# Two attention layers on one image per core: rebuilt around raw x, one turning matmul and jobs of 256 queries

**Profile.** How to read it: one execution, slowest core, us unless ns; L and a number is a source line. 1 busy time by engine, 2 the same in 40 slices (tenths; PEclk the granted TensorE clock), 3 DMA queues, 4 the chain that set the end, 5 groups by cost and what they waited for, 6 DMA issues and landing times.

```text
span 73.5 us, 1767 instructions; the slowest of 8 cores (70.8 to 73.5 us)
## 1 busy us (share of the span) xinstructions
PE 62.1 (84%) x478; PEld 47.7 (65%) x478; DVE 38.6 (52%) x92; ACT 31.9 (43%) x72; POOL 5.3 (7%) x12
## 2 busy tenths in 40 slices
PE   0036998979999999999999968899999999999910
PEld 0025776945967776876777636779878777677700
DVE  1033478778563465853447499763625658520330
ACT  0600583005555363197495223260843834758310
POOL 5601690000000000000000000000000000000000
PEclk9999999999999999999999999755599999999999
DMA  0972000000000000000000000000000000110011
GB/s 0 184 154 84 0 0 0 0 0 4 0 9 0 0 0 0 0 13 0 0 0 0 9 0 0 0 0 0 0 0 0 9 0 0 18 22 9 0 18 18
DMA packets 1540, 1.01 MB, mean 14 GB/s; under 512 B 1147, under 2 KB 1403, under 8 KB 1532
## 3 DMA queue, kind: packets, MB, share of 16 engines
q10 hardware_dynamic: 256, 0.53, 3.2%
q1 hardware_dynamic: 1276, 0.38, 2.8%
HBM read 0.78 MB, written 0.13 MB: 12 GB/s over the span
## 4 chain that ended last, share of the span: by engine, by line
PE 78%; DVE 7%; issue 5%; DMA 4%; ACT 1%; DVEq 1%; ACTq 0%
PE o_ps L411 25%; PE ring_a L375 18%; PE ring_b L393 12%; PE o_ps L333 5%; PE ring_b L365 4%; DMA x_quarters<-x_quarters_in 4%; PE ring_b L385 3%; PE ring_a L357 3%; DVE mx_part L507 2%; PE ring_a L427 2%; PE ring_a L433 2%; PE ring_a L348 2%; PE o_ps L339 2%; PE ring_a L350 1%; DVE bn_parts L453 1%
## 5 line engine op out<-in xcount | busy, mean ns | idle before, releaser
L507 DVE TENSOR_REDUCE mx_part<-ring_a 128x2 f32<-128x512 f32 x32 | 21.9, 690 | 12.5 <-PE ring_a L375 12.0
L304 ACT ACTIVATE probs<-ring_b 128x512 f32<-128x512 f32 x32 | 18.0, 597 | 10.5 <-PE ring_b L393 10.5
L411 PE MATMUL o_ps<-probs,val 128*64 128x128 f32 x256 | 20.8, 291 | 0.0
L375 PE MATMUL ring_a<-x_st,g_st 128*128 128x256 f32 x64 | 17.9, 379 | 0.9 <-DVE g_st L502 0.3
L411 PEld LDWEIGHTS o_ps<-probs,val 128*64 128x64 f32 x256 | 14.1, 141 | 4.0 <-issue 1.3
L375 PEld LDWEIGHTS ring_a<-x_st,g_st 128*128 128x128 f32 x64 | 12.3, 244 | 4.7 <-issue 4.5
L393 PE MATMUL ring_b<-g_st,x_st 128*128 128x256 f32 x64 | 12.8, 318 | 0.0
L393 PEld LDWEIGHTS ring_b<-g_st,x_st 128*128 128x128 f32 x64 | 10.6, 221 | 0.7 <-issue 0.6
L273 ACT CAST g_st<-ring_a 128x256 fp32r<-128x256 f32 x8 | 3.0, 372 | 6.2 <-PE ring_a L357 6.2
L295 ACT ACTIVATE g_st<-ring_b 1x256 fp32r<-1x256 f32 x8 | 3.0, 372 | 5.1 <-PE ring_b L385 5.0
L339 PE MATMUL o_ps<-bn_row,pack_a 128*128 128x1 f32 x2 | 0.6, 348 | 4.9 <-DVE bn_row L455 4.9
(11 more groups left out here) (43 smaller groups left out, 37.7 us busy)
## 6 DMA issues: line engine op xcount, KB each, us to landing
x_rep<-x_rep_in ACTq DMA_DIRECT2D x1, 384.0 KB, 5.8
pack_a<-pack_a_in ACTq DMA_DIRECT2D x1, 129.5 KB, 3.0
x_quarters<-x_quarters_in SPq DMA_DIRECT2D x1, 128.0 KB, 2.9
out<-out_sb SPq DMA_DIRECT2D x4, 32.0 KB, 1.6
pack_b<-pack_b_in SPq DMA_DIRECT2D x1, 115.6 KB
```

Of the source, the lines that this page charges most:

```text
L304: nc.scalar.activation(probs[j % NP][:, :], bank_b(s)[:, :], ACT.Exp, scale=SCALE[l]).then_inc(b_free, 1)
L375: last = nc.tensor.matmul(bank[:, t * BLOCK:(t + 1) * BLOCK], g_st[l][:, tile(b * BLOCK_TILES + t)], x_st[l][0:ROWS, block_cols(k)], start ...
L411: last = nc.tensor.matmul(o_ps[g % NO][q * VW:(q + 1) * VW, 0:BLOCK // 2], val[l][:, kt, :], probs[O_ORDER.index(s) % NP][:, q0:q0 + BLOCK ...
L507: nc.vector.reduce_max(mx_part[l][:, tiles, k:k + 1], bank[:, :].rearrange("p (t k) -> p t k", k=BLOCK), AX).then_inc(a_free, 1)
```

**Timings so far.**

| | before |
|---|---|
| time, median | 75.23 us |
| span of the profiled execution, slowest core | 73.5 us |
| spans of the cores | 70.8 to 73.5 us |
| TensorE matmul busy | 62.1 us (84%), x478 |
| VectorE busy | 38.6 us (52%), x92 |
| ScalarE busy | 31.9 us (43%), x72 |
| GpSimd busy | 5.3 us (7%), x12 |
| share of the chain that ended last | PE 78%, DVE 7%, issue 5%, DMA 4% |

**Task.**

```python
def layer0(x, gamma, beta, wq, bq, wk, bk, wv, bv, wp, bp):   # x: (8, 32, 32, 32)
    h = group_norm(x, groups=8, eps=1e-3) * gamma + beta      # moments over H, W and 4 channels
    q, k, v = h @ wq + bq, h @ wk + bk, h @ wv + bv
    attn = softmax(q @ k^T * 32 ** -0.5)                      # 1024 x 1024 for each image
    return h + (attn @ v) @ wp + bp

def layer1(x, Wf, bf, Wg, bg, Wh, bh, gamma):                 # Wf, Wg: 32 x 4
    q, k, v = x @ Wf + bf, x @ Wg + bg, x @ Wh + bh
    return gamma * (softmax(q @ k^T) @ v) + x                 # no scale

out = layer1(layer0(x, ...), ...)
```

**Patch.** The input arrives once, four quarters of the image stacked on partitions; R matmuls spread the raw x, split in high and low parts, over three stacks of rows, and layer 0's normalization goes into the weights (t1, U, W) and a scale of the query side (g). Layer 0 keeps raw x as its key side. S slots write two banks of 512 and one reduction takes the negated maximum of all 1,024. T is a matmul of the kept output with `turn_w`, which holds layer 1's projections of keys, queries and values and the tokens; added to `from_x`, the part that comes from x, it gives layer 1's inputs, which K turns. In layer 1 the first four query tiles meet the first four key tiles, then the last four, in jobs of their own, which `u` joins. Value matmuls cover 256 queries and alternate between halves of the output bank by key tile. Each engine counts its progress in one semaphore.

```diff
--- before.py
+++ after.py
...
+JOBS = (
+    (0, (0, 1), ALL), (0, (2, 3), ALL), (0, (4, 5), ALL), (0, (6, 7), ALL),
+    (1, (0, 1), KEYS_A), (1, (2, 3), KEYS_A), (1, (0, 1), KEYS_B), (1, (2, 3), KEYS_B),
+    (1, (4, 5), ALL), (1, (6, 7), ALL))
...
+NP, NO = 6, 2
+NPAIRS = 2
+NX = 2
...
 PE_ORDER = (
+    "Z19 P N R0 R1 R2 R3 Z7 U Z1 W Z2 G0 G1 Z1 V0 V1 S0.0 S0.1 G2 G3 S1.0 S1.1 M0 X0.0 X0.1 S2.0 O0.0 X0.2 O0.1 "
+    "X0.3 S2.1 O0.2 M1 O0.3 S3.0 X1.0 T0 X1.1 S3.1 O1.0 X1.2 O1.1 K0 O1.2 X1.3 M2 O1.3 X2.0 X2.1 T1 O2.0 X2.2 "
+    "O2.1 K1 O2.2 X2.3 M3 S4.0 S5.0 O2.3 X3.0 X3.1 T2 O3.0 X3.2 O3.1 X3.3 K2 O3.2 M4 O3.3 M5 X4.0 T3 X4.1 O4.0 "
+    "X5.0 K3 O4.1 X5.1 S6.0 T4 O5.0 S7.0 O5.1 M6 S8.0 T5 X6.0 X6.1 S8.1 O6.0 M7 O6.1 M8 X7.0 T6 X7.1 S9.0 O7.0 "
+    "X8.0 O7.1 X8.1 S9.1 T7 O8.0 X8.2 O8.1 X8.3 O8.2 M9 O8.3 X9.0 X9.1 T8 O9.0 X9.2 O9.1 X9.3 O9.2 O9.3 T9 "
 ).split()
...
+ACT_ORDER = (
+    "h p r0 r1 r2 r3 w g0 g1 v0 v1 g2 g3 m0 x0.0 x0.1 x0.2 x0.3 m1 o0 x1.0 x1.1 x1.2 k0 x1.3 m2 o1 x2.0 x2.1 x2.2 "
+    "k1 x2.3 m3 o2 x3.0 x3.1 x3.2 x3.3 k2 m4 o3 m5 x4.0 x4.1 x5.0 k3 o4 x5.1 a6 o5 m6 a7 x6.0 x6.1 m7 o6 m8 x7.0 "
+    "x7.1 x8.0 o7 x8.1 x8.2 x8.3 m9 o8 x9.0 x9.1 x9.2 x9.3 o9 "
+).split()
+DVE_ORDER = (
+    "Z bn ag msq nm sq ve t0 t1 G uh ul wl l0 l1 b0 s0.0 s0.1 b1 l2 l3 s1.0 s1.1 s2.0 s2.1 s3.0 e0 f0 h0 d0 y0 "
+    "s3.1 q0 e1 f1 h1 d1 y1 q1 s4.0 s5.0 e2 f2 h2 d2 y2 q2 e3 f3 h3 d3 y3 q3 s6.0 i4 c6 s7.0 c7 s8.0 i5 s8.1 u6 "
+    "e6 w6 s9.0 s9.1 u7 e7 w7 e8 w8 e9 w9 "
+).split()
+POOL_ORDER = (
+    "ones one half strip lo pr rstd turn pad0 tok one1 pad1 ks "
+).split()
+STORED = tuple(int(s[1:]) for s in DVE_ORDER if s[0] == "w" and s[1:].isdigit())
...
+        s_ps = [psum(f"s_ps{i}", 2) for i in range(NPAIRS)]
+        x_ps = [psum(f"x_ps{i}") for i in range(NX)]
+        t_ps = psum("t_ps")
+        o_ps = [psum(f"o_ps{i}") for i in range(8 - 2 * NPAIRS - NX - 1)]
...
+        def single(s):
+            return {"R0": s_ps[0][:, 0:BANK], "R1": s_ps[0][:, BANK:2 * BANK], "R2": s_ps[1][:, 0:BANK],
+                    "R3": s_ps[1][:, BANK:2 * BANK], "P": t_ps[:, :], "N": x_ps[0][:, :], "U": x_ps[1][:, :],
+                    "W": t_ps[:, :], "V0": t_ps[:, :], "V1": o_ps[0][:, :]}[s]
...
+                elif kind == "r":
+                    q.wait_ge(pe_done, pe_at(f"R{j}"))
+                    q.run(nc.scalar.copy, x_st[0:STACK, block_cols(j)],
+                          single(f"R{j}")[0:STACK, 0:BLOCK]).then_inc(act_done, 1)
+                elif kind == "w":
...
+                    at = slice(j * C, (j + 1) * C)
+                    q.run(nc.tensor.matmul, single(s)[0:STACK, 0:BLOCK], strip_r[at, 0:STACK], xq_hi[at, :],
+                          start=True, stop=False)
+                    q.run(nc.tensor.matmul, single(s)[0:STACK, 0:BLOCK], strip_r[at, C:P], xq_lo[at, :],
+                          start=False, stop=True).then_inc(pe_done, 1)
...
+                elif kind == "U":
+                    q.wait_ge(pool_done, pool_at("pr"))
+                    q.wait_ge(act_done, act_at("p"))
+                    q.wait_ge(dve_done, dve_at("t1"))
+                    q.run(nc.tensor.matmul, single(s)[0:ROWS, 0:GCOLS], wt("t1"), wt("pr")[:, 0:GCOLS],
+                          start=True, stop=True).then_inc(pe_done, 1)
...
+                        left, right = qs[0:ROWS1, :], ks[0:ROWS1, :]
+                    for h in range(2):
+                        t = tiles[h] if half_job(j) else tiles[k]
+                        first_key = keys[0] * P + (0 if half_job(j) else h * BANK)
+                        last = q.run(nc.tensor.matmul, s_pair(s)[:, h * BANK:(h + 1) * BANK], left[:, cols(t)],
+                                     right[:, first_key:first_key + BANK], start=True, stop=True)
+                    last.then_inc(pe_done, 1)
                 elif kind == "M":
...
+                    left, right = ((x_st, g_st), (ks, qs))[layer]
+                    for n in range(slot_keys(j)):
+                        t = keys[k * slot_keys(j) + n]
+                        last = q.run(nc.tensor.matmul, bank[:, n * width:(n + 1) * width], left[:, cols(t)],
+                                     right[:, job_cols(j)], start=True, stop=True)
...
+                    for i in range(slot_keys(j)):
+                        t = keys[k * slot_keys(j) + i]
+                        h = t % 2
+                        value = (val0, val1)[layer][:, t, 0:VALS]
+                        last = q.run(nc.tensor.matmul, o_bank(j)[h * VALS:(h + 1) * VALS, 0:width], value,
+                                     probs[n % NP][:, i * width:(i + 1) * width],
+                                     start=t < keys[0] + 2, stop=t > keys[-1] - 2)
+                    last.then_inc(pe_done, 1)
...
+                    else:
+                        q.wait_ge(dve_done, last_turn_read(j - 1))
+                    q.wait_ge(act_done, act_at(f"o{j}"))
+                    width, first = ((TURN, 0), (TURN1, TOK - C))[layer]
+                    g = O_KEPT.index(f"o{j}")
+                    for n in range(len(tiles)):
+                        last = q.run(nc.tensor.matmul, t_ps[:, n * (width + 1):n * (width + 1) + width],
+                                     o_sb[g % NO][:, cols(n)], turn_w[:, first:first + width], start=True, stop=True)
+                    last.then_inc(pe_done, 1)
                 else:
...
+                    q.wait_ge(dve_done, dve_at(f"d{j}"))
+                    q.wait_ge(i_loaded, 16)
+                    for n, t in enumerate(JOBS[j][1]):
+                        last = q.run(nc.tensor.transpose, bank[0:2 * C, cols(n)], tok_st[:, t, :].bitcast(F32),
+                                     ident[:, :])
+                    last.then_inc(pe_done, 1)
...
+                    if kind == "s":
+                        q.wait_ge(pe_done, pe_at("S" + s[1:]))
+                        pair = s_pair("S" + s[1:])
+                        if half_job(j):
+                            to = (neg_max_b if j in FIRST_HALF else neg_max)[:, j, :]
+                            what = pair[:, :].rearrange("p (t k) -> p t k", k=BANK)
+                        else:
+                            to, what = neg_max[:, j, k:k + 1], pair[:, :]
+                        q.run(nc.vector.tensor_reduce, to, what, AX, ALU.max, negate=True).then_inc(dve_done, 1)
+                    elif kind == "c":
+                        q.wait_ge(dve_done, dve_at(f"s{j}.0"))
+                        q.run(nc.vector.tensor_tensor, neg_max[:, j, :], neg_max_b[:, j, :],
+                              neg_max[:, FIRST_HALF[j], :].bitcast(F32), ALU.min).then_inc(dve_done, 1)
...
+                    elif kind == "u":
+                        q.wait_ge(act_done, act_at(f"a{j}"))
+                        q.wait_ge(dve_done, dve_at(f"i{FIRST_HALF[j]}"))
+                        q.wait_ge(pe_done, pe_at(f"T{j}"))
+                        for n, t in enumerate(tiles):
+                            last = q.run(nc.vector.scalar_tensor_tensor, out=o_both[:, t, 0:TURN1],
+                                         in0=o_half[:, t, 0:TURN1], scalar=alpha[:, t:t + 1],
+                                         in1=t_ps[:, n * (TURN1 + 1):n * (TURN1 + 1) + TURN1],
+                                         op0=ALU.mult, op1=ALU.add)
+                        last.then_inc(dve_done, 1)
+                    elif kind == "e":
...
+                    elif kind == "f":
+                        q.wait_ge(dve_done, dve_at(f"e{j}"))
+                        for n, t in enumerate(tiles):
+                            last = q.run(nc.vector.scalar_tensor_tensor, out=kq[:, t, :],
+                                         in0=t_ps[:, n * (TURN + 1):n * (TURN + 1) + KQ], scalar=rec[:, j, n:n + 1],
+                                         in1=from_x[:, t, 0:KQ], op0=ALU.mult, op1=ALU.add)
+                        last.then_inc(dve_done, 1)
+                    elif kind == "h":
+                        q.wait_ge(dve_done, dve_at(f"f{j}"))
+                        q.wait_ge(pool_done, pool_at("tok"))
+                        q.run(nc.vector.tensor_copy, high_parts(tok_st, own), kq[:, own, :].rearrange(
+                            "p t (s c) -> p t s c", s=2)).then_inc(dve_done, 1)
+                    elif kind == "d":
+                        q.wait_ge(dve_done, dve_at(f"h{j}"))
+                        q.run(nc.vector.tensor_tensor, low_parts(tok_st, own),
+                              kq[:, own, :].rearrange("p t (s c) -> p t s c", s=2)[:, :, :, 0:D1],
+                              high_parts(tok_st, own)[:, :, :, 0:D1].bitcast(F32), ALU.subtract).then_inc(dve_done, 1)
+                    elif kind == "y":
+                        q.wait_ge(pool_done, pool_at("pad1"))
+                        for n, t in enumerate(tiles):
+                            at = n * (TURN + 1) + KQ
+                            last = q.run(nc.vector.scalar_tensor_tensor, out=values_and_tokens(val1, t),
```

(281 more changed lines are left out.)

568 lines of the change are left out of this document (253 added, 315 removed), and 11 rows, old and new, of tables (ACT_ORDER, PE_ORDER).

**After the run.** Slower: a run takes 36.6% more time than it did.

The changed kernel takes 103.66 us (median of four, 102.22 to 104.23) against 75.23 us; the ratio is 1.366, 95% interval 1.355 to 1.377. Ratios and intervals use only the executions in the chip's fast state (here two of the four), so dividing the medians gives a slightly different figure. Forecast were 65.5 us. The profiled run took 102.22 us and its slowest core spans 100.6 us.

The account below looks back on a forecast made before the run. TensorE was taken as the bound wherever a layer runs freely. The sum was 75.2 - 4 - 4 - 3 + 2 + 1 = 67.2 us; a possible 1.7 us more made 65.5 us likeliest, between 61.0 and 69.5 us.

Parts of the forecast that it names:

- the attention loop: Score and value matmuls of each layer: about as many columns, 1.26 us a unit before, so little gain or loss.
- the seam between layers: Between layers, 44 to 52 us: projections, fillers and late maxima at clock 0.68, to be hidden by joined projections and half-key starts.
- The opening: Start of kernel: one statistics matmul fewer, raw x split meanwhile; first turned scores near 14.5 us, 4 us gained.
- The reductions: In the opening, two maxima over 1,024 replace three or four reductions of 690 ns; about 1.2 us each.
- The rest of the sum: All terms beside the opening: 4 and 3 us saved, 2 and 1 us added, perhaps 1.7 us more saved.
- matmuls removed: Removed matmuls and fillers, counted as 4 us saved.
- waits: Waits and low clock, counted as 3 us saved.
- extra turns: Four token turns, wider turning matmuls, a third output turn for half jobs and two new vector chains: about 2 us added.
- banks: Banks reused sooner, counted as 1 us added.
- The way to the slower side: 256-column value matmuls overlap too little: 0.3 us more per 32 units; with output-bank stalls 76.5 us; chance of slower 0.05.

**Why the prediction was wrong.**

The main cause is TensorE's clock, which has two levels here: the same four value matmuls take 0.58 us at the upper (2.4 GHz) and 1.05 us at the lower (1.2 GHz). The change narrowed the score matmuls from 128 rows of contraction to 98 in layer 0 and to 32 and 33 in layer 1. With that, cores got the upper level late, near 26 us on one and near 58 us, as layer 0 ended, on another, and lost it for good in layer 1, while TensorE was busy all the time. The changed kernel with only those matmuls filled up with rows of zeros took 69.62 us instead of 103.66 us, and the kernel before with its scores cut to 32 rows took 107.07 us instead of 74.89 us. Taking 30 rows of zeros away from the kernel before, which changes no value, already cost 5 us (80.27 us for 75.36 us).

- **The step that the attention loop neither gains nor loses much, because the columns are about as many: this step failed.** Counted in columns it holds: at the upper level one unit of value matmuls takes 0.58 us for 0.59 us before. But it took for granted that the level stays, and at the lower level the unit takes 1.05 us. The profile before showed both levels (0.68 of full clock from 44 to 52 us), and I read the low one only as a cost of the seam between layers that the change would remove. I never asked what the new shapes would do to the clock. The page "TensorE: Matmul & The Clock Gate" of the Trainium skill, Part 1, tells that the lower level is the default and that activity releases it. The two levels are seen here; but being busy by the profile's count did not release the upper one: the slowest core was busy for 36.74 us of 37 (20 to 57 us) and its value matmuls still took 1.05 us a unit.
- **Each layer has its part.** With rows of zeros added to layer 1's score matmuls alone the changed kernel took 79.73 us, the fall gone and the late rise left; to layer 0's alone 85.93 us, the early rise back and the fall left. The metric is that of the slowest core, so the core that rose last set it: 100.6 us where the others took 84.9 to 86.9.
- **The opening, forecast to save 4 us and bring the first turned scores (the scores with keys on partitions) to 14.5 us: missed.** They begin at 19.1 us, for 18.7 before. The reductions had the size forecast (1,221 ns for about 1.2 us). What I left out is TensorE itself, at the lower level here: 19 fillers (matmuls on zeros that nothing reads) hold it from 1.5 to 5.75 us and 7 more for 1.60 us ahead of the weights, four 512-column score instructions take 2.35 us, part of it waiting for the first reductions to free their banks, and the turn of the maxima stands behind them.
- **The rest of the sum came out in total once the clock held.** Without the opening it forecast 5.7 us saved. In the changed kernel with rows of zeros in both layers, from the first turned scores (18.85 us) to the end of the span (68.0 us) are 49.2 us; before there were 54.8 us (18.7 to 73.5 us): 5.6 us saved. The seam between the layers is hidden (TensorE busy for 19.94 us of the 20 from 38 to 58 us), and the whole is 7.0% faster than before (interval 6.4% to 7.7%). The single terms (matmuls removed, waits, extra turns, banks) were not measured apart, so that they are each right isn't shown.
- **The way to the slower side, wide value matmuls that overlap too little: wrong as well.** Put into the kernel before they took 20.6 us for 20.8, and the whole 74.52 us for 74.89 us. Slower did come, but by another way.

**What to carry to other kernels.**

Before a contraction is made shorter, look at what keeps the clock up: fewer rows saved no time at the upper level (a pair of 512-column matmuls took 0.66 us on 32 rows and 0.47 to 0.66 us on 96), and a kernel made mostly of narrow ones may lose the level. Filling the operands with rows of zeros turned a loss of 37% into a gain of 7%. When TensorE's busy time rises while instructions and columns don't, compare the duration of one unchanged unit along the trace, on every core, before looking for waits.

**What the runs showed of the hardware that was not expected.**

- Thirty rows of zeros were worth 5 us in the kernel before: without them it took 80.27 us for 75.36 us, its slowest core rising to the upper level near 36 us, where the kernel before is at it by 23 us.
- Cores that run one program rise at times that differ by over 30 us when the rows are few enough for the level to be in doubt (98 in layer 0; near 26, 37 and 58 us on three cores of one execution). With 128 rows in layer 0 and 96 or 128 in layer 1, the spans of the profiled execution lay within 2.6 us.
- The mean granted clock can read 1.00 for a whole core at the lower level: the kernel before cut to 32 rows shows 0.995 to 1.000 on all cores, though eight value matmuls take 1.05 us on each of them, for 0.59 us at the upper level.
- Score matmuls on 32 rows took 0.65 to 0.66 us a pair at the upper level in five places of the chain; on 96 rows 0.47 to 0.48 us in five places, and 0.66 us in a sixth, between two groups of value matmuls. So it depends on the neighbours too. Why wasn't tried.
- The upper level is not lost at once: it held for 13 us behind layer 1's first 32-row scores on one core (35 to 48 us, zeros added in layer 0 alone) and for 22 us on another (43 to 65 us, changed kernel), TensorE being busy all the while.
- Not separated: whether the rows of the scores or of the turned scores weigh more, and what the clock responds to beyond the rows, as all value matmuls kept 128 rows throughout.
